# A graph network's last projection in two sweeps, and two prefetched chunks of each hop held back

## The diff under test

In the hops SyncE issues the third chunk of hops two and three only when the embeddings' write has landed, and the fourth chunk of every hop only when the first gathered rows have landed. In the last projection the normalised nodes are turned straight from their tile, the turned groups are all kept in SBUF, and the products are made in two sweeps: first the two source tables of all 13 groups (128 columns at once, staged in two buffers), then the two target tables, 64 columns each into banks of their own. In the second sweep ScalarE copies one target table, and VectorE splits the other into three bfloat16 parts as the groups come, where before it did so in one go at the end. VectorE's sum into X and its memset of the accumulator come after the first two one-hots of the edge pass.

```diff
+        HTall = arena[:, ST0 - 2 * G * P:ST0 - 2 * G * P + NJ * BG * P].rearrange("p (j f) -> p j f", j=NJ)
+        stage2 = h1.rearrange("p h f -> p (h f)")
...
 # SyncE
                 for c in range(NCH):
                     u = m * NCH + c
                     wait(sp, s_["hop_mm"], u - BUFS + 1)
+                    if c == BUFS - 2 and m > 0:
+                        sp.wait_ge(s_["emb_out"], 16 * (m + 1))
+                    if c == BUFS - 1:
+                        sp.wait_ge(ev_in[m * NCH % EVS], (m * NCH // EVS + 1) * 16)
                     sp.dma_start(Bb[:, u % BUFS, :], B_d[...]).then_inc(b_in[u % BUFS], 16)
             tables(2, tab3, 2 * D)
-            sp.wait_ge(s_["proj_mv"], 3 * NJ * BG)
+            sp.wait_ge(s_["tgt_ps"], NJ)
...
 # ScalarE
-            std(0, LN_SPLIT)
-            turn(2, 7)
             for r in range(R):
                 act.wait_ge(s_["mm_ok"], EDGE * NG + r + 1)
                 act.copy(idx[:, r, :], srcT[:, r * G:(r + 1) * G]).then_inc(s_["idx_ok"], 1)
+            std(0, LN_SPLIT)
+            def source_stationary(j):
+                act.wait_ge(s_["hT_ps"], 2 * NJ + j + 1)
+                act.copy(HTall[0:DA, j, :], ps[j % 2][0:DA, :]).then_inc(s_["ht_ok"], 1)
+            def source_move(j):
+                act.wait_ge(s_["proj_ps"], (2 * NJ + j + 1) * BG)
+                for u in range(2):
+                    wait(act, tab3_out[u][j % 2], j // 2 * 16)
+                    at, half = j % 2 * BG * 2 * D + u * 4 * D, slice(u * 4 * D, (u + 1) * 4 * D)
+                    act.copy(stage2[:, at:at + 4 * D], ps[2 + j % 2][:, half]).then_inc(s_["proj_mv"], 2)
+            def target_move(j):
+                act.wait_ge(s_["tgt_ps"], j + 1)
+                act.copy(TMP[:, j * BG * D:(j + 1) * BG * D], ps[4 + j % 2][:, 0:BG * D]).then_inc(s_["tgt_a"], 1)
+            source_stationary(0)
+            for j in range(NJ):
+                if j == LN_SPLIT // BG - 1:
+                    source_move(j)
+                    std(LN_SPLIT, NB)
+                    source_stationary(j + 1)
+                    continue
+                if j < NJ - 1:
+                    source_stationary(j + 1)
+                source_move(j)
+            for j in range(NJ):
+                target_move(j)
+            act.wait_ge(s_["tgt_a"], NJ)
...
 # TensorE
-            project(2, W4, 4 * D, DA)
+            def last_turn(j):
+                pe.wait_ge(s_["ln_ok"], 6 if j < LN_SPLIT // BG else 7)
+                wait(pe, s_["ht_ok"], 2 * NJ + j - 1)
+                for b in range(BG):
+                    ins = pe.transpose(ps[j % 2][0:DA, b * P:(b + 1) * P], H[:, (j * BG + b) * DA:(j * BG + b + 1) * DA], ident[:])
+                ins.then_inc(s_["hT_ps"], 1)
+            last_turn(0)
+            for j in range(NJ):
+                if j < NJ - 1 and j + 1 != LN_SPLIT // BG:
+                    last_turn(j + 1)
+                pe.wait_ge(s_["ht_ok"], 2 * NJ + j + 1)
+                pe.wait_ge(s_["proj_mv"], (2 * NJ + j - 1) * BG)
+                for b in range(BG):
+                    ins = pe.matmul(ps[2 + j % 2][:, b * 2 * D:(b + 1) * 2 * D], HTall[0:DA, j, b * P:(b + 1) * P], W4[:, 0:2 * D], start=True, stop=True)
+                ins.then_inc(s_["proj_ps"], BG)
+                if j + 1 == LN_SPLIT // BG:
+                    last_turn(j + 1)
+            for j in range(NJ):
+                wait(pe, s_["tgt_d"], j - 1)
+                wait(pe, s_["tgt_a"], j - 1)
+                for t in (1, 0):
+                    for b in range(BG):
+                        ins = pe.matmul(ps[4 + 2 * t + j % 2][:, b * D:(b + 1) * D], HTall[0:DA, j, b * P:(b + 1) * P],
+                                        W4[:, (2 + t) * D:(3 + t) * D], start=True, stop=True)
+                ins.then_inc(s_["tgt_ps"], 1)
...
 # VectorE
-            dve.wait_ge(s_["proj_mv"], 3 * NJ * BG)
-            chain(dve.tensor_copy(T3[:, 0, :], AG))
-            chain(dve.tensor_tensor(AG, AG, T3[:, 0, :], ALU.subtract))
-            chain(dve.tensor_copy(T3[:, 1, :], AG))
-            chain(dve.tensor_tensor(AG, AG, T3[:, 1, :], ALU.subtract))
-            chain(dve.tensor_copy(T3[:, 2, :], AG))
-            dve.sem_inc(s_["t3_ok"], 1)
-            chain(dve.tensor_tensor(X[:], X[:], TMP, ALU.add))
-            chain(dve.memset(pair[:], 0.0))
             chain(dve.memset(attrT, 1.0))
             dve.sem_inc(s_["ones_ok"], 1)
+            for j in range(NJ):
+                part = ps[6 + j % 2][:, 0:BG * D]
+                rest = AG[:, j * BG * D:(j + 1) * BG * D]
+                first, second, third = [T3[:, x_, j * BG * D:(j + 1) * BG * D] for x_ in range(3)]
+                dve.wait_ge(s_["tgt_ps"], j + 1)
+                chain(dve.tensor_copy(first, part))
+                chain(dve.tensor_tensor(rest, part, first, ALU.subtract))
+                dve.sem_inc(s_["tgt_d"], 1)
+                chain(dve.tensor_copy(second, rest))
+                chain(dve.tensor_tensor(rest, rest, second, ALU.subtract))
+                chain(dve.tensor_copy(third, rest))
+            dve.sem_inc(s_["t3_ok"], 1)
...
             spreader(0, 0, 0)
             spreader(1, 0, 1)
+            dve.wait_ge(s_["tgt_a"], NJ)
+            chain(dve.tensor_tensor(X[:], X[:], TMP, ALU.add))
+            chain(dve.memset(pair[:], 0.0))
             first_units(0, 0)
```

More of the change, by code:

```diff
@@ L250, in gnn_kernel @@
             types_in weights_in flat_ok flat_T flat_mv tiles_ok stair_done dve stair_d x_in ln_var ln_std ln_ok hs_ok hT_ps ht_ok proj_ps
-            half_ps half_mv proj_mv nrm_in nrm_out idx_ok pc_ok rec2_out beg_oh beg_ps off_in off_ps tile_in tile_ps iota_ok
+            half_ps half_mv proj_mv tgt_ps tgt_a tgt_d nrm_in nrm_out idx_ok pc_ok rec2_out beg_oh beg_ps off_in off_ps tile_in tile_ps iota_ok
             tix_ok row_d recs_in oh_ok q_ps q_ok recT cols_ok ohp_ok lhs_ok bmm bev l1_done emb_ok emb_out hop_mm sum_ok ev_a ev_d
@@ L264, in gnn_kernel @@
         tab_out = [sem(f"tab_out{h}") for h in range(2)]
+        tab3_out = [[sem(f"tab3_out{h}{q}") for q in range(2)] for h in range(2)]
+        LAST_OUT = [((h, q), 16 * len(range(q, NJ, 2))) for h in range(2) for q in range(2)]
         def has_nodes(j, b):
@@ L401, in group @@
                             sp.sem_inc(s_["turns_begun"], 1)
+                        q = j % 2 if n == 2 else 0
                         sp.dma_start(tab.rearrange("(p b) f -> p b f", p=P)[:, bass.ds(j * BG + h * hb, hb), :],
-                                     (stage0 if n == 0 else TO)[:, h * hb * width:(h + 1) * hb * width].rearrange("p (b f) -> p b f", f=width)).then_inc(tab_out[h], 16)
-                turns(sp, NJ, group)
+                                     (stage0, TO, stage2)[n][:, (q * BG + h * hb) * width:(q * BG + (h + 1) * hb) * width].rearrange("p (b f) -> p b f", f=width)).then_inc(tab3_out[h][q] if n == 2 else tab_out[h], 16)
+                if n == 2:
+                    for j in range(NJ):
+                        group(j)
+                else:
+                    turns(sp, NJ, group)
             tables(0, tab0, D)
@@ L481, in edge_rows @@
                     sp.dma_start(attrT[0:2 * EA, r, :].rearrange("p (q e) -> p q e", e=P), attr_s[bass.ds(g, 1), :, :, :].rearrange("g q m e -> m (g q) e")).then_inc(attr_in[r], 16)
-            for h in range(2):
-                sp.wait_ge(tab_out[h], 48 * NJ)
+            for (h, q), count in LAST_OUT:
+                sp.wait_ge(tab3_out[h][q], count)
             turns(sp, NG // R, edge_rows)
@@ L549, in _ @@
                                             bass.IndirectOffsetOnAxis(ap=dvI[:, c:c + 1], axis=0)).then_inc(ev_in[u % EVS], 16)
-            for h in range(2):
-                pool.wait_ge(tab_out[h], 48 * NJ)
+            for (h, q), count in LAST_OUT:
+                pool.wait_ge(tab3_out[h][q], count)
             with pool.Fori(0, NG // R) as i:
@@ L638, in move_pair @@
                     tw = width // 2
[L639 to L645, removed]
+                    act.copy(stage0[:, 2 * u * tw:2 * (u + 1) * tw].rearrange("p (b f) -> p b f", b=2), two[:, :, 0:tw])
+                    ins = act.copy(AG[:, cols].rearrange("p (b f) -> p b f", b=2), two[:, :, tw:2 * tw])
                     ins.then_inc(s_["proj_mv"], 2)
@@ L650, in move @@
                     move_pair(j, 1)
-                width = (2 * D, NREL * D, 4 * D)[n]
+                width = (2 * D, NREL * D)[n]
                 act.wait_ge(s_["ln_ok"], ln_parts - 1)
@@ L662, in turn @@
                     lengths(2, LN_SPLIT, NB)
-                elif n == 2:
-                    std(LN_SPLIT, NB)
                 move_pair(0, 1)
@@ L772, in _ @@
                 act.copy(idx[:, r, :], srcT[:, r * G:(r + 1) * G]).then_inc(s_["idx_ok"], 1)
+            std(0, LN_SPLIT)
[24 more added lines that the diff above has]
+            act.wait_ge(s_["tgt_a"], NJ)
             act.copy(ps[5][:, 0:P], iotaN[:]).then_inc(s_["iota_ok"], 1)
```

(4 more changed lines are left out.)

## What the kernel has to compute

```python
h = relu(layernorm(x))                         # layer 3: three hops
emb = acc = h
for _ in range(3):
    emb = segment_sum(edge_weight[:, None] * emb[src], dst)
    acc = acc + emb
x = x + acc / 4
h = relu(layernorm(x))                         # layer 4: edge network
x_source = h @ W_src.T + b_src
x_target = h @ W_tgt.T + b_tgt
c = concat([x_source[src], x_target[dst], edge_attr @ W_edge.T + b_edge], 1)
e = relu(mlp(c))                               # 192 -> 64 -> 32 -> 1
x = x + segment_sum(e[:, None] * x_source[src], dst) + x_target
```

## Where the time went without the edit

| | |
|---|---|
| time, median of 3 runs | 8117.16 us (8117.09 to 8119.75) |
| profiled execution, its own time | 8129.75 us, span 8127.5 us |
| busy share PE / DVE / ACT / POOL | 71% / 58% / 19% / 60% |
| the three hops (chain of waits) | from 4471.00 to 5904.96 us |
| first edge gather | 5985.22 us |
| DMA in the slices of the hops | above 90%, 403 to 427 GB/s |

### Profiler output for the unedited kernel

The page is one execution under the profiler, slowest core; times in us unless marked ns, Lnnn a source line. Parts: engine busy times, 40 slices in busy tenths (PEclk is TensorE's granted clock), DMA queues, the critical chain, the costliest instruction groups (busy, mean ns, idle before and its releaser), DMA issues.

```text
span 8127.5 us, 137608 instructions
## 1 busy us (share of the span) xinstructions
PE 5770.1 (71%) x42680; PEld 4290.0 (53%) x42681; DVE 4730.8 (58%) x10441; ACT 1533.6 (19%) x4319; POOL 4842.6 (60%) x5107
## 2 busy tenths in 40 slices
PE   3666777666757766676664877777767787777777
PEld 2566666666636666665664322222245555555555
DVE  5787888888848788888885000000045555555555
ACT  2111111111131111111110000000033333333333
POOL 0777777777627777777775111111047777777776
PEclk6656555666666565656665998999966666666666
DMA  5444444544544445444443999999923333332332
GB/s 192 77 81 83 83 81 80 84 81 82 88 152 83 82 81 83 83 79 83 81 81 106 407 426 403 426 403 426 427 71 81 81 81 82 82 81 81 81 82 69
DMA packets 795032, 1177.45 MB, mean 145 GB/s; under 512 B 617420, under 2 KB 645485, under 8 KB 766911
## 3 DMA queue, kind: packets, MB, share of 16 engines
q1 hardware_dynamic: 624379, 931.36, 37.4%
q0 software_dynamic: 164496, 230.86, 14.4%
q10 hardware_dynamic: 5684, 9.22, 0.4%
HBM read 919.30 MB, written 258.34 MB: 145 GB/s over the span
## 4 chain that ended last, share of the span: by engine, by line
POOL 40%; DMA 20%; issue 19%; PE 14%; DVE 5%; DVEq 1%; ACT 1%; ACTq 0%; POOLq 0%; SPq 0%
POOL arena L525 24%; POOL arena L557 15%; DMA arena<-B_d 13%; DMA arena<-tab,idx 5%; PE ps L949 5%; PE ps L1002 4%; PE ps L931 2%; DVE ps L1334 1%; DVE arena L1337 1%; DVE arena L1335 1%; PE ps L899 1%; PE ps L1029 1%; DMA tab<-arena 1%; DMA emb_d<-pair 1%; DVE pair L1298 0%
## 5 line engine op out<-in xcount | busy, mean ns | idle before, releaser
L525 POOL DMA_INDIRECT arena<-tab,idx x3232 | 3058.2, 946 | 1166.2 <-issue 1118.6
L557 POOL DMA_INDIRECT arena<-tab,idx x1664 | 1594.6, 958 | 646.0 <-issue 637.8
L949 PE MATMUL ps<-arena 128*128 x6656 | 1370.6, 392 | 852.1 <-DMA arena<-tab,idx 768.4
L949 PEld LDWEIGHTS ps<-arena 128*128 128x128 f32 x6656 | 1309.1, 301 | 925.7 <-issue 924.4
L931 PE MATMUL ps<-arena 128*64 128x98 f32 x15872 | 1346.6, 346 | 455.7 <-DVE arena L1337 448.5
L931 PEld LDWEIGHTS ps<-arena 128*64 128x64 f32 x15872 | 1138.3, 204 | 610.7 <-DVE arena L1337 552.1
L1002 PE MATMUL ps<-arena,ev 128*64 128x512 f32 (+1 forms) x4836 | 1106.2, 604 | 362.5 <-DMA arena<-B_d 274.5
L1002 PEld LDWEIGHTS ps<-arena,ev 128*64 128x64 f32 x4836 | 392.3, 143 | 1076.1 <-issue 738.1
L1335 DVE TENSOR_TENSOR arena<-arena,ps 128x784 f32<-128x784 f32 x992 | 957.3, 965 | 0.0
L1334 DVE TENSOR_TENSOR ps<-arena,ps 128x512 f32<-128x512 f32 x992 | 683.5, 689 | 431.2 <-PE ps L931 431.1
L548 POOL DMA_INDIRECT ev<-emb_d,dvI x186 | 175.9, 946 | 1271.0 <-PE ps L1002 1028.1
(11 more groups left out here) (241 smaller groups left out, 4120.2 us busy)
## 6 DMA issues: line engine op xcount, KB each, us to landing
arena<-B_d SPq DMA_DIRECT2D x186, 3136.0 KB, 24.8
B_d<-arena SPq DMA_DIRECT2D x248, 784.0 KB
arena<-tab,idx POOLq DMA_INDIRECT x4896
arena<-rel_d SPq DMA_DIRECT2D x208, 256.0 KB
tab<-arena SPq DMA_DIRECT2D x26, 1024.0 KB, 3.9
arena<-rec_d SPq DMA_DIRECT2D x63, 257.5 KB
attr_s<-arena SPq DMA_DIRECT2D x13, 512.0 KB, 3.1
arena<-attr_s SPq DMA_DIRECT2D x208, 32.0 KB
```

Source lines behind the costliest of these rows:

```text
L525: pool.indirect_dma_start(ring[:, at:at + D], None, table, bass.IndirectOffsetOnAxis(ap=idx[:, k % R, u:u + 1], axis=0)).then_inc(gather_o ...
L557: pool.indirect_dma_start(gat[:, r, k * 2 * D:(k + 1) * 2 * D], None, tab3, bass.IndirectOffsetOnAxis(ap=idx[:, r, k:k + 1], axis=0)).then ...
L949: ins = pe.matmul(ps[6 + r % 2][:, k * D:(k + 1) * D], S[:, r % 2, k, :], ring[:, bass.ds(at[k], D)], start=True, stop=True)
```

## A guess before measuring

It took the hops as bounded by the DMA engines (above 90%, some 420 GB/s) and the edge pass by GpSimd's gathers; 8117 - 11 (hops) + 3 (edge start) = 8109 us, range 8089 to 8119.

## Measured

New time over old: 0.9977, so close to no change.

The changed kernel takes 8100.8 us (median) beside 8118.8 us of the kernel before; the ratio is 0.9977, 95% interval 0.997 to 0.9983, so 14 to 24 us are gained. Two of its 17 executions took 9651.38 and 15446.94 us; as slow ones they are left out of the ratio, and what slowed them stays open. The profiled execution took 8104.67 us, its span 8102.8 us.

A forecast was written before the change was run, and what follows sets the result against it.

The forecast's parts named there:

- The holds win only time in which the DMA engines stood idle: Hops: held chunks must still be moved, so only idle DMA time is won, minus 11 us in all.
- the first hop: First of the three hops, where only the fourth chunk's hold acts: about 3 us of idle DMA time won.
- The embeddings' write falls from 15.17 to 8 or 9 us: Turns between hops: with two chunks held, the 1.7 MB write drops from 15.17 to 8 to 9 us.
- TensorE begins the hop 8 us sooner: Turns between hops: with the shorter embeddings' write, TensorE starts the hop some 8 us sooner.
- The source sweep saves 16 to 18 us: Last projection: 128 instead of 256 columns take about 1.8 instead of 3.41 us a group; ten groups save 16 to 18.
- the first gather leaves near 5967 instead of 5985: Start of the edge pass: the source sweep's saving lets GpSimd's first gather leave near 5967 instead of 5985.22 us.
- The target sweep costs 48 us: Last projection: 13 target groups, eight 64-column products each, at the message pass's 3.67 us: 48 us, to about 6010.
- At half that price the early start would be kept, 8090 us.: Case for the target products at half price: the edge start keeps its 18 us, kernel at 8090 us.
- Attribute rows, the sum into X and the memset follow: Edge pass: these come after the target sweep, ahead of the first units, which end near 6023.5 instead of 6017.4 us.
- the gather of the fifth group: Edge pass: the gather that left at 6036.94 leaves near 6040; GpSimd idles its early start away, plus 3 us.
- Ends slower if the holds idle the DMA as long as the write gains: Slower case: DMA idles that long and the edge pipeline starts 8 us later, 8125 us; chance of slower 0.08.

## Afterwards

### Why the prediction was right, and which of its terms were off

Forecast were 8109 us from 8117, a range of 8089 to 8119 us, and chances of 0.28 for faster, 0.64 for the same and 0.08 for slower. Measured were 8100.8 us beside 8118.8: 0.23% less, which counts as the same, faster and slower beginning at 2%. The range held the time, but a gain of 8 us was forecast and 18 (14 to 24) were measured. The main cause of the measured gain is the pair of holds in the hops: added alone to the kernel before they measured 0.9983 of its time (0.9974 to 0.9992, about 14 us), while the new projection alone measured 0.9996 (0.9987 to 1.0006), no change that can be measured.

- *The holds win only time in which the DMA engines stood idle: 4 us at each of two turns, 3 us at the first hop, 11 us together.* The mechanism is right. Over 60 us from the end of hop one the engines' busy share rose from 0.83 to 0.94. Holding both chunks until the gathered rows had landed let TensorE begin a hop some 5 us sooner still, and lost 9.7 us against the changed kernel, some 6 of them at the first hop and 1 to 2 at each turn. The term that was mis-sized is the first hop: its write fell from 11.35 to 5.38 us, TensorE began hop one 6 us sooner, and the stretch from the end of the last edge-by-edge pass to the end of hop one fell from 502.7 to 496.9 us (means of two profiles each), 5.8 us where 3 were forecast. From hop to hop the time fell from 486.2 to 481.8 us at both turns, 4.4 and 4.3 us where 4 were forecast; as that 4 was given without a row for the idle time, its closeness is in part luck. Together that is 14.5 us instead of 11.
- *The embeddings' write falls from 15.17 to 8 or 9 us, TensorE begins the hop 8 us sooner.* The write took 8.90 us; TensorE began only 5 us sooner after the hop's end (21.2 instead of 26.5 us), as the gather behind the write took 7.57 us, against 2.33 us where no chunk is issued before it has landed: in the changed kernel the third chunk is issued when the write lands, with the gather. Not foreseen was that one hold alone does nearly as well: 0.9984 with the third chunk's hold alone, 0.9981 with the fourth's.
- *The source sweep saves 16 to 18 us, the first gather leaves near 5967 instead of 5985.* Right, a little low: a group's products took 1.71 instead of 3.41 us, and the first gather left 60.6 instead of 80.3 us behind the third hop.
- *The target sweep costs 48 us, priced by the eight products with 64 moving columns in the message pass.* Right: 44.28 us. *At half that price the early start would be kept, 8090 us.* With both target tables in one product of 128 columns a group's products took 1.72 us and the kernel 8075.3 us beside 8106.2 us of before; the 33rd gather left some 13 us sooner, not 18, for VectorE then set the pace with 2.6 us a group.
- *Attribute rows, the sum into X and the memset follow, so the gather of the fifth group (the 33rd, the first that needs a slot of the ring back) leaves 3 us later than before.* Right in kind: it waited 32.08 us for its index slot and left 133.1 and 132.0 us behind the third hop in two profiles, 132.0 before: 0 to 1 us later, where 3 were forecast. The head start of 20 us was idled away in full. Making both target tables in one product, with ScalarE emptying the banks and the memset ahead of the sweep, showed it: the wait fell to 3.87 us and the time to 0.9951 of before.
- *Not priced:* the kernel before lost some 11 us on its first three gathers (4.9, 5.3 and 4.2 us instead of 0.95), which left beside long VectorE steps; the changed kernel's take about 0.95 us. It would have been a gain, but it too was waited away in front of the fifth group.
- *Ends slower if the holds idle the DMA as long as the write gains.* This didn't come. With both chunks held behind the gather it came at the first hop alone, which took 503.2 us, as long as before; that kernel measured 0.9991 of before.

In the first two profiles the changed kernel is 24.7 us ahead, of which 11.2 us lie ahead of any changed instruction. The kernel before, profiled twice, ended that same stretch at 4428.8 and 4406.9 us, so they are no part of the effect. From there to the end the profiles show 3698.7 and 3691.3 us before, 3685.2 and 3682.7 us after: 11 us less by their means, where the medians differ by 18. Two profiles of one kernel differ by up to 7 us there, so this gap is within their spread; no run shows where it belongs.

### What to carry to other kernels

An earlier first gather is worth nothing when the ring behind it fills before its consumer is ready: ask for the first instruction that must wait for a slot to come back, and price the chain that returns it. When a sweep of small products is split in two, count its products, each with a load of the stationary operand, and not only its columns: two products of 64 columns cost twice one of 128 here (3.41 and 1.71 us a group). Where a queue is kept full by prefetching, a small transfer on which the next stage hangs waits behind it (the write took 15.17 us, and 8.90 with the holds); hold back no more than keeps the engines from standing idle, since holding one chunk more at the first hop gave back the 6 us won there.

### What the runs showed of the hardware

A gather of GpSimd stands still beside some long VectorE instructions. In the kernel before (timeline):

```profile
5985.22 4.89 POOL L557 DMA_INDIRECT arena<-tab,idx  x1 [137.70 <-issue]
5988.09 1.89 DVE L1424 CAST arena<-pair 128x3328 bf16<-128x3328 f32 x1
...
5990.40 5.28 POOL L557 DMA_INDIRECT arena<-tab,idx  x1 [0.30 <-issue]
5993.68 1.89 DVE L1426 CAST arena<-pair 128x3328 bf16<-128x3328 f32 x1
...
6000.80 5.61 DVE L1429 MEMSET pair<- 128x6656 f32 x1 [1.45 <-issue]
6001.72 0.95 POOL L557 DMA_INDIRECT arena<-tab,idx  x1 [0.30 <-issue]
```

The first gather ended 0.13 us after one cast (5990.11 and 5989.98 us), the second 0.11 us after the next; beside the memset a gather took 0.95 us. With the same casts and subtractions cut into pieces of 256 columns the first three gathers took 0.94 to 1.09 us. The Trainium skill, page "SBUF — State Buffer", section "SBUF: two separate sides", says that GpSimd can't write the descriptors of its transfers while VectorE holds the port pair that the two share, as it does in an fp32 SBUF-to-SBUF copy; its section "Who interferes with whom" names casts beside copies. By that rule a gather ends just behind the cast, and the trace agrees. The fastest kernel of this study (both target tables in one product, ScalarE emptying the banks, 8065.5 us) shows that a sum of two SBUF operands does it too:

```profile
5958.04 3.62 DVE L1558 TENSOR_TENSOR X<-X,H 128x3328 f32<-128x3328 f32 x1
...
5958.85 3.63 POOL L570 DMA_INDIRECT arena<-tab,idx  x1 [0.30 <-issue]
```

That gather ended 0.82 us behind the sum. The same page of the Trainium skill, section "Who interferes with whom", has such a sum contend only with GpSimd's reads; an indirect transfer reads its index column from SBUF, which would fit, but no run here took that read away.

In the profile of the kernel with the two sweeps and without the holds TensorE's clock rose inside the source sweep. Chain of waits:

```profile
5911.77 1.71 PE ps L1064 x8
...
5915.66 0.89 PE ps L1064 x8
```

The mean granted clock was 0.83 from 5907 to 5928 us, so that most of that stretch ran at 2.4 GHz, and the first gather left 52.1 us behind the third hop. From 5928 to 5970 us, in the target sweep, it was 0.50 (1.2 GHz) again. All other profiles with the two sweeps show a group's products at 1.71 us throughout the source sweep (the first at 1.89 or 1.90), after the same work; in the changed kernel the granted clock was 0.50 there. Why it rose once stays open; that execution was the fastest of its kernel, 8087.78 us beside a median of 8108.1.
